# Input weights of a patch embedding split before centring, the mean subtracted after the product, and the start-up work reordered

### Which function is being tuned?

```python
def _L0_tok_ref(x, ln1_w, ln1_b, lin_w, lin_b, ln2_w, ln2_b, pos_embedding, cls_token):
    # patches: (64, 36, 768)
    y = _layernorm(patches, ln1_w, ln1_b)             # (x - mu) * rsqrt(var + EPS) * w + b
    y = jnp.einsum('bnp,pd->bnd', y, lin_w) + lin_b   # 768 -> 256
    y = _layernorm(y, ln2_w, ln2_b)
    y = jnp.concatenate([cls, y], axis=1)
    return y + pos_embedding[:, :n + 1]
...
# retrieval of the feed-forward layer
q = (hidden_states @ Wq).reshape(b, t, 2, H, RET // 2)
sim = jnp.einsum('btphn,hkpn->pbthk', q, keys)
```

### What was edited?

The weights are no longer centred. The gain-scaled weights are split directly, and y becomes rstd * product - (mean * rstd * column sum - bias): GpSimd makes mean * rstd (`mr`), and VectorE makes the bracket (`off`) in a pass of its own for every tile. The column sum and the bias row come out of one product of the raw weights with a two-column array (gain in column 0, shift in column 32), are copied by ScalarE, and are spread over the partitions by two one-row products in the midst of the first input product. The similarity fold moves behind the first input product, reads both halves of its operands from 128 partitions and writes four banks. In the first tiles VectorE's order changes: the second tile's split stands right behind the first tile's statistics, and the bias and mask work moves. Loads: rows for the token norm and positions come in three transfers of ready-made arrays in place of twelve and three fills with zero; they, and the similarity operands, are queued earlier; the mask loads move to ScalarE's queue.

```diff
@@ GpSimd
                     make_rstd(0, t, mv1[:, u, 1:2], rstd[:, 0, u:u + 1], rstd1_ready)
+                    pool.wait_ge(rstd1_ready, t + 1)
+                    pool.tensor_tensor(mr[:, u:u + 1], mv1[:, u, 0:1], rstd[:, 0, u:u + 1],
+                                       ALU.mult).then_inc(mr_ready, 1)
@@ VectorE
-                def centre():
-                    dve.wait_ge(col_mean_ps, 1)
-                    for k in range(0, KP, KG):
-                        dve.tensor_tensor(lin_c[:, k:k + KG, :], lin_f[:, k:k + KG, :],
-                                          ps_m[:, 0:D].unsqueeze(1).to_broadcast([128, KG, D]),
-                                          ALU.subtract).then_inc(centred, 1)
+                def low_linear():
                     for k in range(0, KP, KG):
                         dve.wait_ge(lin_hi_ready, k // KG + 1)
-                        dve.tensor_tensor(lin_lo[:, k:k + KG, :], lin_c[:, k:k + KG, :], lin_hi[:, k:k + KG, :],
+                        dve.tensor_tensor(lin_lo[:, k:k + KG, :], lin_f[:, k:k + KG, :], lin_hi[:, k:k + KG, :],
                                           ALU.subtract).then_inc(lin_lo_ready, 1)
@@
                 def fold_bias():
-                    bf16_masks()
-                    dve.wait_ge(bias_ps, 1)
-                    dve.tensor_tensor(lin_bias[:, :], ps_o[0:C, 0:D], lin_bias[:, :], ALU.add).then_inc(bias_ready, 1)
+                    dve.wait_ge(spread_ps, 1)
+                    dve.tensor_copy(colsum[:, :], ps_m[0:C, 0:D]).then_inc(colsum_ready, 1)
+                    dve.wait_ge(w_bias, 16)
+                    dve.tensor_tensor(lin_bias[:, :], ps_y[0:C, 0:D], lin_bias[:, :], ALU.add).then_inc(bias_ready, 1)
@@
                 def embed(t, j, u):
-                    if not late(t, 1):
-                        fold_bias()
+                    dve.wait_ge(mr_ready, t + 1)
+                    if late(t, 1):
+                        dve.wait_ge(y_ready, t)
+                    dve.scalar_tensor_tensor(off[:, :], colsum[:, :], mr[:, u:u + 1], lin_bias[:, :],
+                                             ALU.mult, ALU.subtract).then_inc(off_ready, 1)
                     dve.wait_ge(lin_ps, t + 1)
                     dve.wait_ge(rstd1_ready, t + 1)
-                    dve.scalar_tensor_tensor(y[:, :], ps_l[0:C, 0:D], rstd[:, 0, u:u + 1], lin_bias[:, :],
-                                             ALU.mult, ALU.add).then_inc(y_ready, 1)
+                    dve.wait_ge(off_ready, t + 1)
+                    dve.scalar_tensor_tensor(y[:, :], ps_l[0:C, 0:D], rstd[:, 0, u:u + 1], off[:, :],
+                                             ALU.mult, ALU.subtract).then_inc(y_ready, 1)
@@ VectorE's body
+                    if has(2) and not has(1):
+                        split_xT(*tile_at(j, u, 3))
...
+                    if has(2) and not has(1):
+                        bf16_masks()
-                    if has(3):
+                    if has(3) and (has(1) or not has(2)):
                         split_xT(*tile_at(j, u, 3))
+                    if has(3) and not has(2):
+                        low_linear()
+                        fold_bias()
@@ TensorE
-                def prepare(t, j, u):
-                    column_means()
-                    bias_product()
-                    fold_similarities()
+                def row_products():
+                    pe.wait_ge(w_lin, n_loads_lin)
+                    for k in range(KP):
+                        i = pe.matmul(ps_o[0:QR + 1, 0:D], ln1_wb[:, k, :], lin_w[:, k, :],
+                                      start=k == 0, stop=k == KP - 1)
+                    i.then_inc(rows_ps, 1)
+
+                def spread_rows():
+                    pe.wait_ge(rows_ready, 1)
+                    pe.wait_ge(ones_ready, 1)
+                    pe.matmul(ps_m[0:C, 0:D], ones_f[0:1, :], rows_sb[0:1, :], start=True, stop=True)
+                    pe.matmul(ps_y[0:C, 0:D], ones_f[QR:QR + 1, :], rows_sb[QR:QR + 1, :],
+                              start=True, stop=True).then_inc(spread_ps, 1)
@@ linear
+                        if not late(t, 1) and k == KG:
+                            spread_rows()
@@ TensorE's body
                         if not late(t2, 1):
-                            prepare(*tile_at(j, u, 2))
+                            row_products()
                         linear(*tile_at(j, u, 2))
+                        if not late(t2, 1):
+                            fold_similarities()
@@ SyncE
-                load_xT(1, 0, 1)
-                load_x(1, 0, 1)
                 for dst, src in ((wqf[:, :, :], I["wqf"]), (keys[:, :, :], I["keys"])):
                     sp.dma_start(dst, src).then_inc(w_sim, 16)
+                load_xT(1, 0, 1)
+                for dst, src in loads_rows:
+                    sp.dma_start(dst, src).then_inc(w_b, 16)
+                load_x(1, 0, 1)
                 for dst, src in loads_a2:
                     sp.dma_start(dst, src).then_inc(w_a, 16)
```

More of the change, by code:

```diff
@@ L90, in vit_tower @@
         parity = sb("parity", [128, 2])
-        ln1_w = sb("ln1_w", [128, KP])
-        ln1_b = sb("ln1_b", [128, KP])
         bq = sb("bq", [128, KD])
@@ L117, in vit_tower @@
         mask_moved = sem("mask_moved")
-        rep_ready = sem("rep_ready")
+        rows_ps = sem("rows_ps")
+        rows_ready = sem("rows_ready")
+        spread_ps = sem("spread_ps")
+        w_bias = sem("w_bias")
         bias_ready = sem("bias_ready")
@@ L121, in vit_tower @@
         fold_ready = sem("fold_ready")
-        share_ready = sem("share_ready")
-        col_mean_ps = sem("col_mean_ps")
-        centred = sem("centred")
+        ones_ready = sem("ones_ready")
         lin_hi_ready = sem("lin_hi_ready")
@@ L127, in vit_tower @@
         simw_hi_ready = sem("simw_hi_ready")
-        bias_ps = sem("bias_ps")
         pos_ready = sem("pos_ready")
-        pos_zero = sem("pos_zero")
         h1_stored = [sem("h1_stored0"), sem("h1_stored1")]
@@ L163, in vit_tower @@
             lin_f = sp_("lin_f", [128, KP, D])
-            lin_c = sp_("lin_c", [128, KP, D])
             mask_f = sp_("mask_f", [128, 2 * C + 2 * HB * C])
[L166 to L169, removed]
+            wqf = sp_("wqf", [2 * RET, PH, D])
+            keys = sp_("keys", [2 * RET, PH, NK])
+            ln1_wb = sp_("ln1_wb", [128, KP, QR + 1])
+            rows_sb = sp_("rows_sb", [QR + 1, D])
+            ones_f = sp_("ones_f", [QR + 1, C])
         down_hi = sb("down_hi", [128, KD, NE], F32R)
@@ L361, in vit_tower @@
             lin_bias = sa("lin_bias", [C, D])
+            colsum = sa("colsum", [C, D])
+            off = sa("off", [C, D])
+            mr = sa("mr", [C, 2])
             ln2_w = sa("ln2_w", [C, D])
@@ L418, in vit_tower @@
             rstd1_ready = sem("rstd1_ready")
+            mr_ready = sem("mr_ready")
+            off_ready = sem("off_ready")
+            colsum_ready = sem("colsum_ready")
             rstd2_ready = sem("rstd2_ready")
@@ L452, in vit_tower @@
             block = ca.enter_context(nc.Block())
-            loads_lin = [
-                (ident[:, :], I["ident"]), (ln1_w[:, :], I["ln1_w"]), (ln1_b[:, :], I["ln1_b"]),
+            loads_a = [
+                (parity[:, :], I["parity"]), (bk[:, :], I["bk"]), (bq[:, :], I["bq"]), (ident[:, :], I["ident"]),
             ]
-            loads_a = [(lin_bias[:, :], I["lin_b"].to_broadcast([C, D])), (parity[:, :], I["parity"])]
             loads_a2 = [
                 (wv[:, :, :], I["wv"]), (wk[:, :, :], I["wk"]), (wq[:, :, :], I["wq"]),
-                (bk[:, :], I["bk"]), (bq[:, :], I["bq"]), (bv[:, :], I["bv"].to_broadcast([C, D])),
+                (bv[:, :], I["bv"].to_broadcast([C, D])),
                 (nident[:, :], I["nident"]), (bo[:, :], I["bo"].to_broadcast([C, D])), (wo[:, :, :], I["wo"]),
@@ L463, in vit_tower @@
             loads_mask = [(mask_f[r * QR:r * QR + 4, :], I["mask"]) for r in range(NQ)]
[L464 to L471, removed]
+            loads_rows = [(ln2_w[:, :], I["ln2_w"]), (pos_add[:, :], I["ln2_b_cls"]), (pos[:, :], I["pos"])]
             loads_b = [
@@ L476, in vit_tower @@
             ]
-            n_loads_lin = 16 * (len(loads_lin) + 1)
+            n_loads_lin = 16 * 2
             n_loads_a = 16 * (len(loads_a) + len(loads_a2) + len(loads_mask))
@@ L548, in _ @@
                 pool.memset(mask_f[:, :], 0.0).then_inc(mask_zero, 1)
[L549 to L552, removed]
+                pool.memset(ones_f[:, :], 1.0).then_inc(ones_ready, 1)
                 pool.memset(sum_lhs[:, :], 1.0).then_inc(const_c, 1)
@@ L642, in fold_gain @@
                         dve.tensor_tensor(lin_f[:, k:k + KG, :], lin_w[:, k:k + KG, :],
-                                          ln1_w[:, k:k + KG].unsqueeze(2).to_broadcast([128, KG, D]),
+                                          ln1_wb[:, k:k + KG, 0:1].to_broadcast([128, KG, D]),
                                           ALU.mult).then_inc(fold_ready, 1)
```

(92 more changed lines are left out.)

### Where does the old version spend its time?

One profiled execution on the slowest core, in us unless ns is written; L12 is line 12 of the kernel. 1 busy time (PEld: TensorE's weight loads), 2 busy tenths in 40 slices (PEclk: granted clock), 3 DMA queues, 4 the chain that ended last, 5 costly groups with the idle time before them and its releaser, 6 DMA issues.

```text
span 660.2 us, 16531 instructions
## 1 busy us (share of the span) xinstructions
PE 624.2 (95%) x6320; PEld 565.5 (86%) x6320; DVE 555.0 (84%) x1157; ACT 386.7 (59%) x697; POOL 232.7 (35%) x431
## 2 busy tenths in 40 slices
PE   4799999999999999796999999999999999999977
PEld 3678888888888887686989999999999999999975
DVE  4476878888888888754999999999999999999994
ACT  2226353536353536527877777777777777777640
POOL 1155757565656566720222112122222221101110
PEclk9779999999999999898899999999999999999989
DMA  8472222121212111003333333444444433333430
GB/s 255 111 303 76 68 61 88 52 94 51 95 49 97 49 55 40 14 10 123 65 70 76 72 69 71 86 88 89 89 88 88 89 69 64 62 64 66 81 79 13
DMA packets 25683, 53.30 MB, mean 81 GB/s; under 512 B 3782, under 2 KB 14320, under 8 KB 24928
## 3 DMA queue, kind: packets, MB, share of 16 engines
q1 hardware_dynamic: 19744, 33.56, 15.9%
q0 software_dynamic: 5184, 18.88, 15.7%
q10 hardware_dynamic: 704, 0.19, 0.2%
HBM read 28.87 MB, written 4.85 MB: 51 GB/s over the span
## 4 chain that ended last, share of the span: by engine, by line
PE 51%; ACT 2%; DVE 1%; issue 1%; DVEq 0%; ACTq 0%
PE ps_o L1457 10%; PE ps_s L217 5%; PE ps_s L218 5%; PE ps_s L216 5%; PE ps_s L1446 5%; PE ps_yl L216 3%; PE ps_yl L218 3%; PE ps_yl L217 3%; PE ps_o L1431 3%; PE ps_o L1433 3%; PE ps_o L1432 3%; PE ps_x L259 1%; PE ps_x L260 1%; PE ps_x L261 1%; PE ps_x L248 1%
## 5 line engine op out<-in xcount | busy, mean ns | idle before, releaser
L1188 POOL DMA_DIRECT2D coef<-pair x36 | 31.8, 882 | 254.1 <-DVE pair L1252 214.3
L604 POOL TENSOR_TENSOR diag<-nident,mx 112x448 bf16<-112x448 f32 x88 | 85.0, 988 | 32.6 <-DVE mx L698 32.6
L1388 ACT ACTIVATE epair<-pair,neg_lse 128x1024 f32<-128x1024 f32 x76 | 81.2, 1141 | 17.8 <-DVE neg_lse L1231 17.8
L1239 DVE TENSOR_TENSOR pair<-sims 128x1024 f32<-128x1024 f32 x76 | 91.3, 1224 | 0.0
L1457 PE MATMUL ps_o<-up,wT 128*128 128x256 f32 x304 | 71.5, 390 | 5.0 <-DVE wT L1283 5.0
L865 ACT ACTIVATE kT<-ps_x,bk 128x112 f32<-128x112 f32 x44 | 13.2, 350 | 102.8 <-PE ps_x L1010 102.8
L1457 PEld LDWEIGHTS ps_o<-up,wT 128*128 128x128 f32 x304 | 59.4, 196 | 14.6 <-DVE wT L1283 5.5
L1341 ACT ACTIVATE gate<-ps_s,bg 128x256 f32<-128x256 f32 (+1 forms) x80 | 30.5, 469 | 53.6 <-PE ps_s L218 53.6
L698 DVE TENSOR_REDUCE mx<-ps_s 112x4 f32<-112x448 f32 x88 | 49.9, 610 | 3.3 <-PE ps_s L963 2.6
L216 PE MATMUL ps_yl<-hfT_hi,down_lo 128*128 128x256 f32 (+1 forms) x160 | 47.1, 294 | 5.4 <-ACT silu L1352 5.4
L1252 DVE SCALAR_TENSOR_TENSOR pair<-pair,best,epair 128x1024 f32<-128x1024 f32 x38 | 48.6, 1279 | 0.0
(11 more groups left out here) (153 smaller groups left out, 1946.5 us busy)
## 6 DMA issues: line engine op xcount, KB each, us to landing
coef<-pair POOLq DMA_DIRECT2D x36, 512.0 KB, 5.0
xT<-in_xT SPq DMA_DIRECT2D x22, 336.0 KB, 4.4
xin<-in_x SPq DMA_DIRECT2D x22, 336.0 KB, 4.7
hx<-h_dram SPq DMA_DIRECT2D x19, 128.0 KB, 3.8
hr<-h_dram SPq DMA_DIRECT2D x19, 128.0 KB, 3.4
h_dram<-h SPq DMA_DIRECT2D x21, 111.0 KB
out<-hr SPq DMA_DIRECT2D x18, 128.0 KB, 1.9
down<-in_down SPq DMA_DIRECT2D x1, 1024.0 KB, 7.7
```

The costliest lines, as they stand in the source:

```text
L604: pool.tensor_tensor(diag[0:C, heads, :], nident[:, :].unsqueeze(1).to_broadcast([C, HB, C]), mx[:, heads].unsqueeze(2).to_broadcast([C, H ...
L1239: dve.tensor_tensor(pair[:, n, :, :], sims[:, t % 2, 0, n, 0:XR].unsqueeze(2).to_broadcast([128, XR, NK]), sims[:, t % 2, 1, n, :].unsquee ...
L1388: act.activation(epair[:, n, :, :], pair[:, n, :, :], ACT.Exp, bias=neg_lse[:, n:n + 1]).then_inc(q["epair_ready"], 1)
```

### What were the times without the change?

| what | value |
|---|---|
| median of 3 runs | 662.14 us (659.61 to 664.42) |
| the profiled execution's own time | 662.02 us |
| its span | 660.2 us |
| TensorE matmul busy | 624.2 us (95%) |
| VectorE busy | 555.0 us (84%) |
| ScalarE busy | 386.7 us (59%) |
| GpSimd busy | 232.7 us (35%) |
| mean granted TensorE clock | 0.974 |

### What did the forecast say?

The prediction had TensorE waiting in steady tiles for the row maxima that follow y. From 662 us it took 11 us won at the start and added 11 us lost in the loop: 662 us, range 655 to 669.

### Did it help?

The kernel now needs 2.5% more time.

The changed kernel took 678.07 us (676.25 to 679.33) against 660.87 us for the kernel before: a ratio of 1.0249, 95% interval 1.0219 to 1.0279. It is slower, by 17 us, and outside the forecast range. Its profiled execution took 677.69 us, with a span of 675.9 us.

What follows compares the result with a forecast made beforehand.

Steps and rivals of the forecast that it cites:

- The start, 11 us won: First tiles: earlier weight and second-tile splits and a later fold bring the second product 8 to 9 us earlier; gain 8 to 14.
- the bound named for the second product: Start: the second input product would begin near 20.5 to 21 us, bounded by the end of the similarity fold.
- TensorE would hold its high clock: Start: without the 4.95 us idle stretch, TensorE may stay at 1.00, so 18 matmuls cost 1.8 instead of 3.3 us.
- The loop, 11 us lost: Steady tiles: mr and off between GpSimd's root and y cost 0.6 us in each of 18 tiles; range 8 to 15.
- the price per tile: Steady tiles: mr 0.2 us plus handoff and off 0.48 us, about 0.75 us, taken as 0.6 us after little absorption.
- The count of tiles: Loop: the 0.6 us loss was charged to 18 steady tiles, beside a start gain of 11 us.
- The way to slower that it named: Low clock at start wins only 6 us, every tile pays 0.85 us (15 us): 671 us; slower by over 1% 0.28.

### Why was the prediction wrong?

The forecast was no change (662 us): 11 us won at the start, 11 us lost in the loop. The kernel became 17 us slower. The main cause is the correction for the mean in every tile: GpSimd's product mr and VectorE's pass off stand in series between GpSimd's reciprocal root and y. With these two added to the kernel before and nothing else changed, it took 680.59 us instead of 661.69 us, 18.9 us more; with these two taken out of the changed kernel, it took 651.02 us instead of 678.07 us, 27 us less. The start of y in the traces (us), by tile, shows where the time goes:

| kernel | median us | tile 0 | tile 1 | tile 3 | tile 4 | tile 21 | one step, tiles 4 to 21 |
|---|---|---|---|---|---|---|---|
| before | 661.69 | 24.31 | 33.37 | 53.15 | 64.32 | 253.61 | 11.13 |
| changed | 678.07 | 18.80 | 26.49 | 47.24 | 59.28 | 267.95 | 12.27 |
| before, mr and off added | 680.59 | 24.23 | 33.06 | 52.27 | 64.41 | 270.93 | 12.15 |
| changed, without mr and off | 651.02 | 17.88 | 24.76 | 41.77 | 52.95 | 242.26 | 11.14 |
| changed, mr kept, no off | 656.40 | 17.89 | 24.98 | 44.41 | 55.59 | 247.06 | 11.26 |
| changed, hb after off | 669.40 | 17.86 | 25.55 | 45.67 | 57.30 | 259.90 | 11.92 |

Here hb is GpSimd's residual addition, which falls beside off in each tile. The two kernels without off leave the mean term out of y. The median of before is the one measured with the four experiments.

Point by point:

- The start, 11 us won: right in size only without the two passes. Without mr and off the changed kernel is 10.7 us faster than the one before, all of it in hand by the fifth y (11.4 us), after which its steps are those of before. With the passes in both kernels the new start wins 5.1 us at the fifth y (59.28 against 64.41 us) and 2.5 us in the medians (678.07 against 680.59 us, spreads that overlap). The first embedding at 18.80 us and the second product at 20.77 us came when estimated, but the bound named for the second product, the end of the similarity fold, was not the one: the fold ended at 18.25 us, and the product waited for the second tile's split, which ended at 20.72 us. That TensorE would hold its high clock failed in the changed kernel: the clock fell to 0.50 between 19 and 22 us in nearly every variant, and the second product ran at 0.50. From 20 to 40 us it averaged 0.66 before and 0.67 in the changed kernel. Without mr and off the clock was back at 1.00 by 24 us (0.92 from 20 to 40 us); in the changed kernel it stood at 0.50 until 30 us and fell again at 37 us. With mr alone kept it averaged 0.68, so off is not needed for the long low stretch.
- The loop, 11 us lost: the right mechanism, and the step that failed, by the price per tile. The prediction put the two passes at about 0.75 us per tile, took off some of it as slack, and counted 0.6 us in 18 tiles. The step of tiles 4 to 21 grew by 1.14 us, which is 19.4 us in 17 steps. Two things were missed there. First, nearly nothing was absorbed: with hb kept away from off, y starts 0.91 to 1.01 us after the root's end in tiles 7 to 20, where it was 0.10 to 0.11 us before, and the step of tiles 4 to 21 still grew by 0.78 us, a little over the 0.75 us before the deduction, since the row maxima that TensorE waits for follow y on VectorE at once. TensorE's wait for them went from 3.1 to 13.7 us between 60 and 260 us. Second, off clashes with hb. Alone off takes 0.48 us; where hb starts first, as in 14 of the 22 tiles, it takes 0.92 to 1.01 us. The prediction took off's time from y, which reads its product from PSUM and runs beside hb unharmed, while off reads two tiles of SBUF. Keeping them apart gave back 8.7 us. A lower clock did not lengthen the steps: from 60 to 260 us it was 1.00 before and 0.99 in the changed kernel, where one low stretch made one step 1.1 us longer than those like it.
- The count of tiles: the prediction charged mr and off from the fifth tile on and let the start win its 11 us in full. By the fifth y they cost another 6.3 us in the changed kernel (59.28 against 52.95 us at tile 4). Beside the old start the same passes, clash included, moved that y by only 0.1 us (64.41 against 64.32 us), so the 6.3 us come of the passes and the new start together; the longer low clock is one candidate, and its share was not separated. The steps and these tiles make 19.4 + 6.3 = 25.7 us of the 27 us between the two medians; the last 1.1 us of the spans' difference fall behind the last y.
- The way to slower that it named, 6 us won and 15 us lost, had the right sign and reason. Its 6 us is near the 5.1 us that the start won beside the passes by the fifth y. Its total of 671 us was too small, again by the loss per tile.

Split by the medians, mr with its handoff costs 656.40 - 651.02 = 5.4 us, off itself 669.40 - 656.40 = 13.0 us, and letting hb run beside off 678.07 - 669.40 = 8.7 us. Against that stands the 10.7 us of the start, which leaves 16.4 us lost. The split holds beside the new start only: beside the old one mr and off together cost 18.9 us.

The Trainium skill, page "SBUF — State Buffer", section "SBUF: two separate sides", says that a VectorE operation with two SBUF inputs and a GpSimd operation that reads SBUF exclude one another for a whole instruction, whichever starts first. The trace agrees that whichever starts second runs longer: off, with colsum and bias both in SBUF, takes 0.93 us behind an hb that began 0.08 us before it, and hb takes 0.97 us instead of 0.73 us where off began 0.09 us before it; y, whose first input is in PSUM, takes 0.48 us beside hb. That the exclusion lasts the whole instruction the trace does not show: that off ended at 169.02 us, 0.29 us after that hb, and not the 0.48 us it takes alone.

### What carries over to other kernels?

Work saved once at the start must be weighed against what it adds to every tile: here a start worth 10.7 us was bought with 27 us, because the added pass sat between one engine's last result and the step that everything else follows. Where two engines already pass a tile back and forth with a tenth of a microsecond to spare, price an added serial step in full, with its handoffs, in every tile from the first one, and do not deduct a short wait further down (here 0.17 us ahead of the row maxima) as slack. And a gain at the start and a loss in the loop need not add up: measure each with the other present and absent. A new pass also has to be checked against what the neighbouring engine does at that moment: an elementwise pass with two SBUF inputs nearly doubled beside a GpSimd addition that leaves the pass over the PSUM product at 0.48 us.

### What was not expected of the hardware?

- A 112x256 pass of VectorE over two SBUF tiles took 0.48 us alone and 0.93 us when a 0.72 us GpSimd addition had started 0.08 us before it; the same addition took 0.97 us where it started 0.09 us after the pass, and 0.73 us when moved behind it.
- The similarity fold, as 32 matmul records, took 3.78 us with operands on 64 partitions and 2.00 us with the two halves on 128 partitions, at a granted clock of 1.00 both times. The bank layout changed with it, so which of the two did it is open.
- TensorE's clock fell to 0.50 at 20 to 21 us in the trace before, in the changed one and in that without mr and off, though it had been busy without a gap from 9.65 us on in the first of them and idle since 18.25 us in the second. Why it came back at 23 us without mr and off and at 30 us in the changed kernel is open.
